# A two-layer graph network on one core: a chunked node stage, with the first gathers of layer two moved into it

### Which function is being tuned?

```python
def _L0_gnn_ref(h, src, dst, ...):
    Q, K, V = ((h @ W).reshape(n, H, DH) for W in (Wq, Wk, Wv))
    score = einsum('ehd,ehd->eh', K[src], Q[dst]) / sqrt(DH)
    score = exp(clip(score, -5.0, 5.0))
    wV = segment_sum(V[src] * score[:, :, None], dst)
    z = segment_sum(score, dst)
    x = h + ((wV / (z + 1e-06)).reshape(n, D) @ Wo + bo)
    x = _ln(x, ln1_g, ln1_b)
    y = relu(x @ W1 + b1) @ W2 + b2
    return _ln(x + y, ln2_g, ln2_b)

def _L1_gnn_ref(node_embeddings, edge_index, edge_types, ...):
    for r in range(5):
        q, k, v = (einsum('eh,khd->ekd', x, W[r]) for x, W in ((x_dst, W_Q), (x_src, W_K), (x_src, W_V)))
        logits = (q * k).sum(-1) / 4 + attn_bias[r]
        attn = softmax of logits over the edges of type r with the same dst
        out = out + segment_sum(attn[:, :, None] * v, dst)
    h = out.reshape(n, 128) @ out_proj_w.T + out_proj_b + node_embeddings
    return layernorm(h) * ln_gamma + ln_beta

h = maximum(layernorm(x), 0);  x = x + L0(h, src, dst, ...)
h = maximum(layernorm(x), 0);  x = x + L1(h, edge_index, edge_type, ...)
```

### What was edited?

In the node stage the two biases that are added to whole tiles are added during the first edge stage instead (`residuals`), so that the node stage adds neither. Statistics of the first two norms are taken block by block as the sums come. The first norm's scaling moves from ScalarE to VectorE (`centre`), that of the second is shared by the two, and the third norm (statistics, deviation, scale) is taken for one chunk of five blocks at a time. The projection is an unrolled loop of 37 rounds: round m makes keys and values of block m and queries of block m - 12, so that the first 12 rounds have keys and values alone and the last 12 queries alone. When all keys and values are stored, GpSimd issues the first 32 gathers of layer two within the node stage, into a ring that both edge stages now share; the gathers of `edges1` begin with step 8. The closing stage's projection waits for its inputs chunk by chunk, its prepared rows are made two in a step, and each of its stores is made in two parts. The last rows of a join are handed on in another order.

```diff
+    def residuals(self, dve):
+
+        dve.wait_ge(self.rows_loaded, 32)
+        for j, tile in enumerate((self.net.h, self.net.x)):
+            for c in range(0, NB, CHUNK):
+                part = tile[:, c:c + CHUNK, :]
+                self.chain(dve, dve.tensor_tensor(part, part, spread(self.added_rows[:, j, :].unsqueeze(1),
+                                                                     [P, CHUNK, D]), ALU.add))
+                yield
...
-        PEELED = 18
+        PEELED = 21
...
+        LAG = 3 * BUFS
...
+        FIRST = 3 * CHUNK
+        LEAD = 3
...
+            for m in range(NB + LAG + 1):
+                if m < NB:
+                    store_kv(m)
+                if m > LAG:
+                    store_q(m - LAG - 1)
...
+            pool.wait_ge(first_idx, 1)
+            for k in range(BUFS):
+                pool.wait_ge(kv_stored[k], 16 * len(range(k, NB, BUFS)))
+            for s in range(UNIT):
+                for i in range(G):
+                    pool.indirect_dma_start(net.kv[:, s, i, :], None, net.kv1,
+                                            bass.IndirectOffsetOnAxis(ap=net.idx[:, s, i:i + 1], axis=0))\
+                        .then_inc(net.gathered[s], 16)
...
+            def centre(c):
+                for b in range(c, c + CHUNK):
+                    dve.tensor_scalar(t1[:, b, :], net.h[:, b, :], net.rstd[:, b:b + 1], net.shift[:, b:b + 1],
+                                      ALU.mult, ALU.add).then_inc(v_done, 1)
+                done[0] += CHUNK
+                dve.wait_ge(v_done, done[0])
...
-            dve.tensor_tensor(t1[:, :, :].rearrange("p b (h d) -> p (b h) d", d=DH),
-                              ps[:, 0:NB * D].rearrange("p (n d) -> p n d", d=DH),
-                              spread(zr[:, :].unsqueeze(2), [P, NB * H, DH]), ALU.mult).then_inc(ready, 1)
-            dve.wait_ge(bo_loaded, 16)
-            chain(dve.tensor_tensor(net.h[:, :, :], net.h[:, :, :], row(0), ALU.add))
+            for first, last in ((0, 16), (16, NB)):
+                dve.tensor_tensor(t1[:, first:last, :].rearrange("p b (h d) -> p (b h) d", d=DH),
+                                  ps[:, first * D:last * D].rearrange("p (n d) -> p n d", d=DH),
+                                  spread(zr[:, first * H:last * H].unsqueeze(2), [P, (last - first) * H, DH]),
+                                  ALU.mult).then_inc(ready, 1)
+
+            def spread_of(b, turn):
+
+                dve.wait_ge(taken, b + (NB * turn + 1))
+                dve.bn_stats(block_of(net.st, b), block_of(net.h, b)).then_inc(stats, 1)
...
+                if there(b - 1):
+                    spread_of(b - 1, 0)
...
+            def scale_block(n):
+                part = slice(n * CHUNK, (n + 1) * CHUNK)
+                dve.wait_ge(std3, n + 1)
+                dve.reciprocal(net.rstd3[:, part], net.rstd3[:, part]).then_inc(scale3, 1)
+                dve.wait_ge(scale3, 2 * n + 1)
+                dve.scalar_tensor_tensor(out=net.shift3[:, part], in0=mv3[:, part, 0], scalar=-1.0, in1=net.rstd3[:, part],
+                                         op0=ALU.mult, op1=ALU.mult).then_inc(scale3, 1)
...
-            layer_norm_stats(dve, net, net.h, stats, aggr, 2)
+            spread_of(NB - 1, 1)
+            layer_norm_stats(dve, net, net.h, stats, aggr, 2, collect=False)
             layer_norm_scale(dve, net, std_ready, scale_ready, 2)
+            dve.wait_ge(scale_ready, 4)
             for c in range(0, NB, CHUNK):
                 part = slice(c, c + CHUNK)
-                dve.wait_ge(normed, NB + c + CHUNK)
-                chain(dve.tensor_tensor(t1[:, part, :], t1[:, part, :], row(4, CHUNK), ALU.mult))
-                chain(dve.tensor_tensor(t1[:, part, :], t1[:, part, :], row(5, CHUNK), ALU.add))
+                if c < FIRST:
+                    dve.wait_ge(centred, c + CHUNK)
+                else:
+                    centre(c)
+                chain(dve.tensor_tensor(t1[:, part, :], t1[:, part, :], row(3, CHUNK), ALU.mult))
                 chain(dve.tensor_tensor(net.x[:, part, :], t1[:, part, :], net.x[:, part, :], ALU.add))
+                if c:
+                    scale_block(c // CHUNK - 1)
                 for b in range(c, c + CHUNK):
                     dve.bn_stats(net.st[:, b, :], net.x[:, b, :]).then_inc(stats, 1)
-            layer_norm_stats(dve, net, net.x, stats, aggr, 3, collect=False)
-            layer_norm_scale(dve, net, std_ready, scale_ready, 3)
+                dve.wait_ge(stats, 2 * NB + c + CHUNK)
+                n, at = c // CHUNK, c // CHUNK * AGGR
+                st, mv, tmp = (t[:, part, :] for t in (net.st, mv3, net.tmp_rows))
+                mean, var, half, both = mv[:, :, 0], mv[:, :, 1], tmp[:, :, 0], tmp[:, :, 1]
...
+                dve.scalar_tensor_tensor(out=var, in0=half, scalar=0.25, in1=both, op0=ALU.mult, op1=ALU.add)\
+                    .then_inc(aggr3, 1)
+            scale_block(NB // CHUNK - 1)
 
             def split(b, k, first):
-                dve.wait_ge(evacuated, (b + 1) * R)
+                dve.wait_ge(evacuated, (b + (LAG + 1)) * R)
                 if there(b - BUFS):
-                    dve.wait_ge(stores[k], (b - k) * (32 // BUFS))
+                    dve.wait_ge(q_stored[k], (b - k) * (16 // BUFS))
...
+            def deviation(n):
+                part = slice(n * CHUNK, (n + 1) * CHUNK)
+                act.wait_ge(aggr3, (n + 1) * AGGR)
+                act.activation(net.rstd3[:, part], mv3[:, part, 1], ACT.Sqrt, bias=eps[:, 0:1], scale=1.0)\
+                    .then_inc(std3, 1)
+
+            def normal(b):
+                if b % CHUNK == 0:
+                    act.wait_ge(scale3, 2 * (b // CHUNK + 1))
+                act.activation(net.h[:, b, :], net.x[:, b, :], ACT.Relu, bias=net.shift3[:, b:b + 1],
+                               scale=net.rstd3[:, b:b + 1]).then_inc(normed, 1)
+
+            def take_turned(b):
+                act.wait_ge(turned, b + (2 * NB + 1))
+                act.copy(net.h[:, b, :], ps[:, b % 2 * BANK:b % 2 * BANK + P]).then_inc(copied, 1)
+
+            def evacuate(m):
+                j = m % BUFS
+                old = m - BUFS
+                if 0 <= old < NB:
+                    act.wait_ge(kv_stored[j], (old // BUFS + 1) * 16)
+                if old >= LAG:
+                    act.wait_ge(parts, (old - LAG + 1) * 4)
+                c = slice(0 if m >= LAG else D, 3 * D if m < NB else D)
+                for r in range(R):
+                    act.wait_ge(banked, m * R + r + 1)
+                    at = (2 + r) * BANK
+                    act.copy(qkv[:, j, r, c], ps[:, at + c.start:at + c.stop]).then_inc(evacuated, 1)
+
+            deviation(0)
+            for b in range(LEAD):
+                normal(b)
+            for b in range(NB):
+                if 0 < b < NB // CHUNK:
+                    deviation(b)
+                if b + LEAD < NB:
+                    normal(b + LEAD)
+                take_turned(b)
+                if b:
+                    evacuate(b - 1)
+            for m in range(NB - 1, NB + LAG):
+                evacuate(m)
...
-                        pe.matmul(ps[:, (2 + r) * BANK:(2 + r) * BANK + 3 * D], at[:, j, :],
-                                  wr[:, r, :, :].rearrange("p a d -> p (a d)"), start=True, stop=True)\
-                            .then_inc(banked, 1)
-
-            over_blocks_unrolled(pe, project)
-            project(NB, 1, False, (False, True))
...
+            def project(m):
+                if m < NB:
+                    pe.wait_ge(copied, m + (2 * NB + 1))
+                for r in range(R):
+                    at = (2 + r) * BANK
+                    if m:
+                        pe.wait_ge(evacuated, (m - 1) * R + r + 1)
+                    if m < NB:
+                        last = pe.matmul(ps[:, at + D:at + 3 * D], net.h[:, m, :],
+                                         wr[:, r, 1:3, :].rearrange("p a d -> p (a d)"), start=True, stop=True)
+                    if m >= LAG:
+                        last = pe.matmul(ps[:, at:at + D], net.h[:, m - LAG, :], wr[:, r, 0, :], start=True, stop=True)
+                    last.then_inc(banked, 1)
+
+            turn(0)
+            for m in range(NB + LAG):
+                if m + 1 < NB:
+                    turn(m + 1)
+                project(m)
...
-            sp.dma_start(self.net.out[b * NODES:(b + CHUNK) * NODES, :].rearrange("(b p) d -> p b d", p=NODES),
-                         self.net.closed[0:NODES, b:b + CHUNK, :]).then_inc(self.stored, 16)
-        sp.wait_ge(self.stored, 16 * self.PARTS)
+            rows = self.net.out[b * NODES:(b + CHUNK) * NODES, :].rearrange("(b p) d -> p b d", p=NODES)
+            for p in (slice(0, EVEN), slice(EVEN, NODES)):
+                sp.dma_start(rows[p, :, :], self.net.closed[p, b:b + CHUNK, :]).then_inc(self.stored, 16)
...
+                pe.wait_ge(again, (c + 1) * CHUNK)
```

(167 more changed lines are left out.)

24 lines of the change are left out of this document (10 added, 14 removed).

### What does the profiler show before the change?

The page is one execution under the profiler, slowest core; times in us unless marked ns, Lnnn a source line. Parts: engine busy times, 40 slices in busy tenths (PEclk is TensorE's granted clock), DMA queues, the critical chain, the costliest instruction groups (busy, mean ns, idle before and its releaser), DMA issues. The chain is left out here.

```text
span 2569.3 us, 56843 instructions
## 1 busy us (share of the span) xinstructions
PE 1926.5 (75%) x12597; PEld 1484.0 (58%) x12598; DVE 1716.1 (67%) x4147; ACT 1204.0 (47%) x3809; POOL 1713.2 (67%) x1787
## 2 busy tenths in 40 slices
PE   4789878877788788754956777777777777778774
PEld 2577767766677677644534555555555555555543
DVE  5677776455555555465757777777877777777764
ACT  4444444444444444445734444444544444444454
POOL 3677777777777777710037777777777777777771
PEclk9555565656665666567977777676777777777766
DMA  6544444444444444540799666666666666666651
GB/s 163 143 125 130 125 123 130 130 130 126 129 130 131 128 129 131 135 78 1 288 321 262 163 158 159 154 162 162 157 159 158 158 157 157 160 158 158 154 121 37
DMA packets 278269, 377.86 MB, mean 147 GB/s; under 512 B 69925, under 2 KB 216658, under 8 KB 278212
## 3 DMA queue, kind: packets, MB, share of 16 engines
q0 software_dynamic: 84560, 235.19, 35.7%
q1 hardware_dynamic: 189946, 140.21, 19.8%
q10 hardware_dynamic: 3708, 1.84, 0.3%
HBM read 321.30 MB, written 57.39 MB: 147 GB/s over the span
## 5 line engine op out<-in xcount | busy, mean ns | idle before, releaser
L1960 POOL DMA_INDIRECT kv_<-kv,idx_ x912 | 880.2, 965 | 477.7 <-issue 266.3
L1267 POOL DMA_INDIRECT kv<-kv,idx x808 | 784.4, 971 | 259.5 <-issue 237.2
L1393 PE MATMUL psum<-msg,oh 128*128 128x128 f32 x1616 | 533.8, 461 | 62.8 <-issue 45.4
L2355 PE MATMUL psum<-q,oht_ 128*128 x2736 | 358.1, 255 | 223.9 <-DVE prod_ L2188 199.6
L2355 PEld LDWEIGHTS psum<-q,oht_ 128*128 128x128 bf16 x2736 | 260.9, 104 | 347.2 <-issue 285.9
L1393 PEld LDWEIGHTS psum<-msg,oh 128*128 128x128 f32 x1616 | 379.3, 291 | 91.9 <-issue 91.4
L1382 PE MATMUL psum<-q,oht 128*128 x2424 | 321.5, 286 | 130.8 <-DVE prod L1334 128.1
L1334 DVE TENSOR_TENSOR prod<-kv,psum 128x512 f32<-128x512 f32 x202 | 138.9, 688 | 410.0 <-DMA kv<-kv,idx 405.3
L2387 PE MATMUL psum<-msg_,oh_ 128*48 128x144 f32 x1824 | 351.3, 358 | 17.7 <-ACT oh_ L2139 13.2
L1382 PEld LDWEIGHTS psum<-q,oht 128*128 128x128 bf16 x2424 | 245.2, 116 | 178.9 <-issue 140.2
L2387 PEld LDWEIGHTS psum<-msg_,oh_ 128*48 128x48 f32 x1824 | 269.4, 157 | 106.2 <-issue 72.1
(11 more groups left out here) (330 smaller groups left out, 2924.9 us busy)
## 6 DMA issues: line engine op xcount, KB each, us to landing
rows_<-key_rows SPq DMA_DIRECT2D x228, 128.0 KB, 3.9
rows<-local_rows SPq DMA_DIRECT2D x202, 128.0 KB
table<-out_ SPq DMA_DIRECT2D x228, 78.8 KB
kv<-qkv SPq DMA_DIRECT2D x25, 660.0 KB
kv_<-kv,idx_ POOLq DMA_INDIRECT x912
kv<-kv,idx POOLq DMA_INDIRECT x808
q_parts<-q_parts SPq DMA_DIRECT2D x25, 480.0 KB
q<-q_parts SPq DMA_DIRECT2D x25, 480.0 KB, 9.4
```

The source lines that it names most:

```text
L1267: pool.indirect_dma_start(kv[:, s, i, :], None, net.kv0, bass.IndirectOffsetOnAxis(ap=idx[:, s, i:i + 1], axis=0))\
L1393: pe.matmul(net.psum[:, cols(blocks[i] * D, D)], oh[:, s, i, :], msg[:, s, i, 0:D], start=False, stop=False, skip_group_check=True)
L1960: pool.indirect_dma_start(kv[:, s, i, :], None, net.kv1, bass.IndirectOffsetOnAxis(ap=idx[:, s, i:i + 1], axis=0))\
L2355: last = pe.matmul(ps[:, i * D:(i + 1) * D], oht[:, o, i * P:(i + 1) * P], q1[:, cols(groups[i] * (3 * D) + part * D, D)], start=(part == ...
```

### How fast was the old version?

| what | before |
|---|---|
| median of the runs | 2576.08 us |
| the profiled execution | 2570.95 us |
| its span | 2569.3 us |
| PE (TensorE matmul) busy | 1926.5 us, 75% |
| DVE (VectorE) busy | 1716.1 us, 67% |
| ACT (ScalarE) busy | 1204.0 us, 47% |
| POOL (GpSimd) busy | 1713.2 us, 67% |
| gathers of layer two, 912 on POOL | 880.2 us busy, 965 ns each |
| gathers of layer one, 808 on POOL | 784.4 us busy, 971 ns each |

### What happened to the run time?

Change in run time: -0.26%.

The changed kernel takes 2568.01 us (median of 17 runs, 2563.46 to 2572.41) against 2574.71 us for the kernel before (17 runs, 2565.33 to 2582.74): a ratio of 0.9974, 95% interval 0.9964 to 0.9984, or 6.7 us less. The two profiled executions happen to be equal, 2570.70 us after and 2570.95 before, so their spans (2569.1 and 2569.3 us) don't show the gain; their stages show where time was lost and won.

A forecast was written before the change was run, and what follows sets the result against it. It took GpSimd's gathers to bound the second edge stage and TensorE the projections; -28 (gap) + 37 (projection) - 10 (early gathers) - 8 (closing) = -9 us gave 2567 us, range 2546 to 2590.

The forecast's parts named there:

- The gap ahead of the projections: Node stage: some 10 of TensorE's 29.6 us wait left, 9.9 us of statistics vanish into loops; 28 us off.
- The projection, forecast 37 us longer: Node stage: separate key/value and query rounds lengthen the projection from an estimated 95 us to 132.
- Keys and values alone: Projection's first twelve blocks, without queries: some 2.7 us each, held back at first by VectorE's chunks.
- the hold-up: Start of the projection: VectorE's chunks hold back the first key and value blocks by about 8 us.
- rounds with both: Projection's middle 13 blocks: 3.6 us each, since queries load weights of their own.
- the queries alone: Projection's last twelve blocks: limited by VectorE's splits, 37 us, then an ending of 8.
- the ending: End of the projection, behind the twelve blocks of queries alone: 8 us.
- hide in its tail: Node stage's end: the first 32 gathers, 40 us of GpSimd, would be hidden there.
- 10 were forecast: Second edge stage's start: gather 33 waits an estimated 30 us for first messages, before 40; returns 10 us.
- the limit of the old projection: Projections before the change: TensorE bounds them, 85.0 us for 25 blocks, 3.4 each; VectorE's query splits take 76.40.
- The closing stage, 8 us: Closing projection: need not wait from 2522.5 to 2528.4 us, and split stores save a little more; 8 us off.
- save a little more: Closing stage's split stores: a small saving, counted within the 8 us together with the removed wait.

### Why was the prediction right in its sum and wrong in its terms?

The main cause of the measured 6.7 us is the closing stage. The kernel before with the closing stage's changes alone took 2553.98 us, 18 us less (ratio 0.9929, 0.9908 to 0.9950); the change without them took 2584.75 us, 12 us more (1.0044, 1.0032 to 1.0056). The forecast of 2567 us met 2568.01 by luck, because two misses of opposite sign cancelled: it had the node stage and the early gathers at 1 us in the kernel's favour, where they cost 12, and the closing stage at 8 us, where it gave 15 in the trace of the changed kernel (13.5 and 19.1 in those with one half alone) and 18 by the runs. One term was missing: that the kernel reaches the node stage some 4 us later, at 1120.8 us on average of four traces (1119.5 to 1122.5) instead of 1116.6 of two (1115.7 and 1117.5), was put at nothing.

**The gap ahead of the projections, forecast 28 us shorter: right.** From the node stage's start to the first matmul of the projection it was 106.7 us before and 81.3 after, 25.4 less. The norm taken by chunks and the statistics taken inside the loops do what was said. With the first gathers back in the edge stage, and with each block's queries made beside its own keys and values instead of twelve blocks later, 16.5 us of this carried through: the node stage took 182.5 us instead of 199.0.

**The projection, forecast 37 us longer: right in its parts, and short at its end.** Keys and values alone took 35.6 us for twelve rounds (40 forecast with the hold-up), rounds with both 43.1 us for thirteen (47), and the queries alone 41.0 us to the last split (45 with the ending, which was to include the stage's close). The sum to the last split is 119.7 us, and with the first gathers put back into the edge stage the node stage closed 4 us after it. What was added beyond the forecast is the 16 us from the last split to the next stage, below. From its first matmul to the next stage the projection took 135.8 us instead of 92.3, 43 longer.

**The first 32 gathers were to "hide in its tail", behind the last keys and values: this step failed.** The tail had room for 23 of them. Keys and values were stored at 1289.5 us, the last split ended at 1323.4, and the gathers ran to 1335.5; the stage can't close before they are issued, so the edge stage began at 1339.55 us. What they bring there is small: the 33rd gather, the first that the edge stage issues itself, came 34.9 us into the stage instead of 42.6, 7.7 us where 10 were forecast, because it waits for the first messages (the first are made from 1373.00 to 1373.68 us, and GpSimd's wait for them ends at 1373.72), and these wait for queries that are loaded only after the node stage has ended (TensorE's first use of them is at 1353.0 us). With the same gathers put back behind the border the kernel took 2560.82 us (ratio to before 0.9946 instead of 0.9974), 7 us less.

**The trail, queries made twelve blocks behind keys and values, is what costs most.** It was priced as longer rounds; what it does is to keep VectorE waiting. VectorE's splits of the queries into three parts are a serial 76 us, which can start when the first query is there. Queries that trail by twelve blocks come some 22 us later, and everything behind shifts. With the first gathers in the edge stage and the trail of twelve blocks set to none, the kernel took 2538.69 us, 22 us less than the 2560.82 with the trail. A kernel with both the closing changes and the chunked node stage, but with neither the trail nor the early gathers, is thus 1.35% faster than before, where the whole change is 0.26%. The forecast also took TensorE alone for the limit of the old projection. From 1234 to 1314 us of the kernel before, TensorE was busy for 75.2 of the 80 us, VectorE for 71.8, and the transfer engines for 0.97 of the time at 351 GB/s: stores and splits were as near the limit, and both wait when queries come late. With the trail, and the first gathers in the edge stage, the transfer engines' share was 0.62, 0.90 and 0.46 in the rounds without queries, with both and with queries alone.

**The closing stage, 8 us: the first part was right, the second was short.** The wait of about 6 us for all prepared rows went, as said: the stretch from the last gather to the first closing matmul fell from 52.6 to 45.7 us. The stores cut in two were to "save a little more", some 2 us. From the first closing matmul to the end it was 40.9 us and is 32.8, 8.1 less, in two parts. The first 4.5 us had no term in the forecast and lie in the loop: ScalarE now normalizes a chunk before it takes the next deviation, so that a chunk of VectorE starts every 4.25 us (2550.08, 2554.33, 2558.57) instead of every 5.70 (2542.59, 2548.30, 2554.00), and a table load of 1.28 us, which stood in the first chunk's deviation, is made ahead of the stage. The other 3.6 us lie in the last store, which is the term that was too small. The last instruction of VectorE and the last transfer of the kernel before, from its timeline:

```profile
2560.70 0.82 DVE L1839 TENSOR_TENSOR q<-q,x 128x640 f32<-128x640 f32 x1
...
2561.55 0.26 SPq L1735 DMA_DIRECT2D out<-q  x1
```

and of the changed kernel:

```profile
2564.10 0.82 DVE L1968 TENSOR_TENSOR q<-q,x 128x640 f32<-128x640 f32 x1
2564.95 0.84 SPq L1863 DMA_DIRECT2D out<-q  x2
```

From the start of that last issue to the end of the span it is 7.8 us before and 4.2 after. The other kernels agree: 4.2 us in all three with the cut stores, 10.6 in the one with whole stores. No run had the cut stores alone. The share of the transfer engines that is busy, in 40 slices, shows the difference, for the kernel before from 2540 us to its end:

```profile
DMA  0000033332001333310013333000232333333100
```

and for the changed one from 2548 us to its end:

```profile
DMA  0000009950001099340000994000009951993000
```

A store of 125 rows never kept more than three tenths of them busy; cut into 112 and 13 rows, it reaches nine tenths. The Trainium skill has the rule, on the page "DMA: Bandwidth & Descriptors", in "Why a DMA increments its semaphore by 16 and not by 1": the number of engines is the largest one up to 16 that divides the outer sizes of the access patterns on both sides. By that rule, as an estimate, 125 rows take 5 engines, 0.31 of 16, and 112 rows take all 16. Both rows above agree with it.

What the runs don't settle: the kernels with the biases moved into the first edge stage need 13.3 to 14.7 us from its last gather to the node stage, against 11.8 and 12.1 in the two with that stage as before. That is 1 to 3 us of the 4 or so that they come later. The ten additions themselves run at 424 to 470 us, far from there, so what costs this time stays open.

### What carries over to other kernels?

Work moved ahead of a stage border gains only what the next stage can use: a prefetch whose ring is freed by a chain that begins with another load (here the queries) shortens the next stage by the depth of the ring less that chain, and it costs whatever it holds the earlier stage open. Before one output of a fused loop is put off to let another finish first, look for the serial engine that consumes the output put off: its busy time counts from the first piece that it gets. And when several changes come in one, time the parts one by one; here a gain of 18 us hid a loss of 12.

### What did the runs show of the hardware?

The gathers issued beside the splits were slower, and in a pattern of two. GpSimd's timeline of the changed kernel across the end of the splits:

```profile
1319.78 1.41 POOL L1528 DMA_INDIRECT ring<-kv,idx_  x1 [0.30 <-issue]
1321.49 1.02 POOL L1528 DMA_INDIRECT ring<-kv,idx_  x1 [0.31 <-issue]
1322.82 1.42 POOL L1528 DMA_INDIRECT ring<-kv,idx_  x1 [0.30 <-issue]
1324.54 0.95 POOL L1528 DMA_INDIRECT ring<-kv,idx_  x1 [0.30 <-issue]
```

VectorE's instructions with two operands in the same time:

```profile
1319.54 0.82 DVE L616 TENSOR_TENSOR q_parts<-rest,q_parts 128x640 bf16<-128x640 f32 x1
...
1320.87 0.82 DVE L612 TENSOR_TENSOR rest<-qkv,q_parts 128x640 f32<-128x640 f32 x1
...
1322.59 0.82 DVE L616 TENSOR_TENSOR q_parts<-rest,q_parts 128x640 bf16<-128x640 f32 x1
```

Each of the first three gathers starts while such an instruction runs, with 0.58, 0.20 and 0.59 us of it left, and each is longer than the fourth, alone, by 0.46, 0.07 and 0.47: the rest of the instruction less 0.12 us. So a gather waits for the instruction that it meets. The same holds for all 23 gathers issued beside the splits, also for the first, which met 0.45 us and is 0.32 longer; the nine behind the splits take 0.94 to 0.95 us each. The rest of this trace tells which instructions count. In the first edge stage 145 gathers start during VectorE's product with both inputs in SBUF (line 1371): they are longer by the rest of it less 0.12 us, all within 0.05 us, and unchanged where less than that was left. In the second edge stage 226 start during its products with one input in SBUF and one in PSUM (lines 2318 and 2369): none takes more than 0.98 us, though up to 0.68 us of the product was left. Two gathers fit into one split (3.04 us), which is why 32 of them took 46 us (1289.5 to 1335.5) where 40 were expected. The Trainium skill, "SBUF — State Buffer", "Who interferes with whom", states that a VectorE instruction with two inputs in SBUF contends with a GpSimd instruction that reads SBUF, and that one with at most one such input, outside certain fast modes, does not. The rows agree with both, if a gather counts as an instruction that reads SBUF, where its row numbers lie; a kernel made to test it was not run.
